# A decoder kernel: the same steps in a new order on all five queues

## The chip, the cores and the metric
The kernel runs on one core of a Trainium2 chip. The metric is the time of one execution in device microseconds (us); three runs of the kernel before took 892.78 to 893.91, median 893.53.

## The reference
The input x is 16 sequences of 256 rows by 256 columns in float32, with a context of the same shape. Three sublayers follow one another, each of the form x = layernorm(x + f(x)).

- A, a scan layer. x is projected to 544 columns, convolved over 4 taps and split into a value, a gate (silu) and 32 scores. The weight of a row is exp(score) times a decay. The value's features are a polynomial times cos and sin of the value by four angles; weight times features are summed along the sequence (a running sum), divided by the running sum of the weights, scaled by the root mean square, multiplied by two small matrices, gated, and projected out.
- B, attention by autocorrelation on the context: Q and K in 16 heads, their circular correlation by Fourier transform, the mean over a head's columns, the 5 largest lags with a softmax over them, V rolled by these lags and summed, and an output projection.
- C, a low-rank expert layer with a router: with Q = x W_Q and K = x W_K, 8 experts of rank 64 multiply Q V by the running sum of K W; a softmax router weights the experts, and U leads back. This is done twice (forward, and with the inverse matrices), and the output is projected by W_O.

The core of C, cut from the reference:
```
xV = einsum('btd,kdr->btkr', Q_side, V);  yW = einsum('btd,kdr->btkr', K_side, W)
prod = xV * cumsum(yW, axis=1)
out = einsum('btkr,kdr->btd', prod * weights[..., None], U) + weights @ b
```

## The kernel before
The 16 sequences go in 8 chunks of two, 512 rows as a tile of 128 partitions by 512. Three chunks are in work at a time: A of chunk i, B of chunk i-1, C of chunk i-2. The work is cut into small steps, such as `a_sums(i, m)` or `c_own(i, j)`: functions of one to some 32 instructions. Each engine's queue (SP for the loads, TensorE, ScalarE, GpSimd, VectorE) is a list of such calls written out in the code, one after the other, and an engine does its list strictly in that order. There is no scheduler at run time: a step begins with waits on the semaphores of the steps that it needs, and its last instruction ticks its own. So a step that waits holds all that is behind it on its queue.

The names that matter here:

- A on TensorE: `a_scores` (L699), `a_project(i, j)` (L709, four parts of the projection), `a_sums(i, m)` (L726, the small matrices, m from 0 to 3, after VectorE's scans of the two units of m), `a_squares(i)` (L739, sums of squares, after the accumulating DMAs that GpSimd issues, L2271, from squares that ScalarE made), `a_out(i, n)` (L751, two halves). On VectorE: `alphas` (L2421 to L2426, once, it waits for the load of alpha, the last of the loads "u"), `a_conv(i, j)` (L2458), `a_scores` (L2476 to L2481), `a_den(i)` (L2490 and L2493, the running sum of the weights), `a_fraction` (L2500), `a_poly` (L2507 and L2510, from the spread scores "per"), `a_moments` (L2520), `a_scan` (L2528), `a_weight` (L2536 and L2538, after `a_squares`), `a_heads(i, h)` (L2545 and L2549, after all sums), `a_residual(i, n)` (L2571 with a layer norm's statistics, after `a_out(i, n)`).
- B: `b_fold` (VectorE, L2580 to L2587, folds context or x for the transform), `b_transform` (TensorE, L769), `b_spectrum(i, name)` (L785), `b_corr`, `b_wt`, `b_wf`, then `b_mix` (VectorE, L2676), `b_back` (ScalarE, TensorE L834 and VectorE L2684), `b_out` (TensorE, L844) and `b_residual` (VectorE, L2691).
- C: `c_running(i, j)` (TensorE, L902, the running sums' product, j from 0 to 7), `c_own(i, j)` (L911, the row's own), `c_scale(i, j)` (VectorE, L2740, the spread weights times the bank of `c_running`), `c_prod(i, j)` (L2748, that times the bank of `c_own`), `c_out` (L927). SP's `spread(i, j)` (L432) broadcasts the router's weights into one of four slots; slot j is free again after `c_prod(i, j - 4)`.

PSUM has eight banks: A uses 0 to 2, B 3 and 4, C 5 to 7, so each step has to wait for the reader of what was in its bank. `c_own(i, 1)` writes the bank of `c_running(i, 0)`, and is free to start after `c_scale(i, 0)`:
```
BANK_C.update({("c", _j): 5 + 2 * _j % 3, ("x", _j): 5 + (2 * _j + 1) % 3})
```
The raw weights come by `load_weights(part)` on SP; `fold` steps (TensorE L603, ScalarE) multiply some of them together while chunk 0 is in A. ScalarE's functions need one of three tables, and each change of table is an ACT_TABLE_LOAD.

Of the kernel before, what the change touches and what calls it, by code (L numbers as in the profile page):

```python
# [195 lines left out]
def decoder_kernel(nc, x, ctx_in, out_proj, wq, bq, wk, bk, wv, bv, wo, bo, f_q, f_k, f_ot, f_invt, v_fwd,  # L196
# [3 lines left out]
    with ctx:  # L200
# [177 lines left out]
        def _(sp):  # L378
# [128 lines left out]
            load_residual(4)
            spread(2, 6)
            spread(2, 7)
            spread_factor(4, 0)  # L510
            spread_factor(4, 1)
            spread_scores(5, 0)
            load_ctx(5)
            load_x(6)
            spread_scores(5, 1)
            spread(3, 1)
            spread(3, 0)
            store(2, 0)
            load_x(7)
            spread(3, 5)  # L520
            store(2, 1)
            spread(3, 2)
            spread(3, 3)
            load_residual(5)
            spread(3, 4)
            spread(3, 6)
# [3 lines left out]
            load_ctx(6)  # L530
            spread_scores(6, 1)
            spread_scores(6, 0)
            store(3, 0)
            store(3, 1)
            spread(4, 0)
            spread(4, 4)
            spread(4, 1)
            spread(4, 2)
            spread(4, 3)
            spread(4, 6)  # L540
            spread(4, 7)
            spread(4, 5)
            spread_factor(6, 0)
            spread_factor(6, 1)
            store(4, 0)
            load_residual(6)
            spread_scores(7, 1)
            spread_scores(7, 0)
            load_residual(7)
            store(4, 1)  # L550
            spread(5, 0)
            spread(5, 3)
            spread(5, 1)
            spread(5, 4)
            spread(5, 5)
            spread(5, 2)
            load_ctx(7)
            spread(5, 6)
            spread(5, 7)
# [12 lines left out]
            spread(7, 0)  # L572
            spread(7, 1)
            spread(7, 2)
            spread(7, 6)
            spread(7, 5)
            store(6, 0)
            spread(7, 3)
            spread(7, 4)
            spread(7, 7)  # L580
# [15 lines left out]
        def _(pe):  # L596
# [361 lines left out]
            a_project(0, 2)  # L958
            a_project(0, 3)
            fold(0)  # L960
# [9 lines left out]
            fold(10)  # L970
            fold(11)
            a_sums(0, 0)
            fold(12)
            fold(13)
            a_sums(0, 1)
            fold(14)
            fold(15)
            fold(16)
            fold(17)
# [18 lines left out]
            a_project(1, 2)  # L998
            a_project(1, 3)
            b_transform(0, "xf", 0)  # L1000
            b_transform(0, "xf", 1)
            b_spectrum(0, "qa")
            b_spectrum(0, "qb")
# [19 lines left out]
            c_transpose(0, 0)  # L1023
            a_out(1, 0)
            c_transpose(0, 1)
            a_out(1, 1)
            c_hidden(0, 0)
            c_hidden(0, 1)
            a_project(2, 1)
            c_hidden(0, 2)  # L1030
            c_hidden(0, 3)
            c_own(0, 0)
            c_logits(0)
            b_transform(1, "xf", 0)
            b_transform(1, "xf", 1)
            c_turn(0)
            a_project(2, 2)
            a_project(2, 3)
            c_weights(0)
            b_spectrum(1, "qa")  # L1040
            b_spectrum(1, "qb")
            c_running(0, 0)
            c_running(0, 1)
            b_spectrum(1, "kb")
            b_spectrum(1, "ka")
            c_own(0, 1)
# [1325 lines left out]
        def _(dve):  # L2372
# [1055 lines left out]
```

How the kernel before makes its waits and increments, by code:

```python
            def load_x(i):  # L383
                if i > 1:
                    sp.wait_ge(*PE_A.at(i - 2, "zs"))
                    sp.wait_ge(*PE_A.at(i - 2, "z", 3))
                sp.dma_start(xt[i % 2][:, :, :], x_t[i]).then_inc(xa_in[i % 2], 16)
# [6 lines left out]
            def spread_scores(i, h):  # L394
                if not is_first(i):
                    sp.wait_ge(*VEC_A.at(i - 1, "g", h))
                sp.wait_ge(*ACT_A.at(i, "exp"))
                for k, quarter_ in halves(h):
                    if h and k:
                        continue
                    rows_ = slice(0, P) if h else slice(k * H, (k + 1) * H)
                    for b in range(SEQ):
                        per_channel(per[rows_, h, :], zs, quarter_ * H // HD, b).then_inc(spread_p[h], 16)
# [1 line left out]
            def spread_factor(i, h):  # L405
                sp.wait_ge(*ACT_A.at(i, "f"))
                sp.wait_ge(*ACT_A.at(i, "cos", UNITS - 1))
                for b in range(SEQ):
                    per_channel(frac[:, h, :], den, h * P // HD, b).then_inc(spread_f[h], 16)
# [1 line left out]
            def load_residual(i):  # L411
                if not is_first(i):
                    sp.wait_ge(*PE_B.at(i - 1, "xf", 1))
                sp.dma_start(xs_a[:, :, :], rows(x, i)).then_inc(xr_in, 16)
# [1 line left out]
            def load_ctx(i):  # L416
                if not is_first(i):
                    sp.wait_ge(*PE_B.at(i - 1, "cf", 1))
                sp.dma_start(cin[:, :, :], rows(ctx_in, i)).then_inc(ctx_loaded, 16)
```

## Time and profile before
| | |
|---|---|
| runs | 893.91, 892.78, 893.53 us (median 893.53) |
| the profiled execution | 892.9 us, of which the span of the trace is 891.1 |
| TensorE busy | 823.9 us, 92% of the span |
| VectorE busy | 754.2 us, 85% |
| ScalarE busy | 488.0 us, 55% |
| GpSimd busy | 98.0 us, 11% |
| mean granted clock of TensorE | 0.973 |

A share of busy time is a mean over the whole span. The kernel has a head, in which only A of chunk 0 and the folds run, a long middle, in which three chunks overlap, and a tail with C of chunk 7 alone, so the stretches are read one by one. A float32 matmul of the program has two records in the trace, so counts there are twice those of the order. In brackets a timeline says how long an engine stood idle ahead of an instruction and which engine's result ended that.

### The profile page before, as it was taken

How to read it: one execution, taken by the hardware profiler on the slowest of the kernel's cores; microseconds unless marked ns; L12 is line 12 of the kernel's file. 1: busy time of each engine (PE TensorE's matmuls, PEld its weight loads, DVE VectorE, ACT ScalarE, POOL GpSimd, SP SyncE). 2: the span in 40 equal slices, each digit the busy share in tenths (PEclk: the TensorE clock that was granted, in tenths of full speed). 3: DMA queues.
4: the chain of work that ended last, by engine and by line, in shares of the span. 5: the costliest groups of instructions: out<-in, count | busy, mean ns of one | idle time of the engine just before them, and what ended most of it. 6: DMA issues, size and time to landing. Idle time of an engine off the chain costs nothing.

```text
span 891.1 us, 11684 instructions
## 1 busy us (share of the span) xinstructions
PE 823.9 (92%) x4040; PEld 489.4 (55%) x4040; DVE 754.2 (85%) x1351; ACT 488.0 (55%) x774; POOL 98.0 (11%) x164
## 2 busy tenths in 40 slices
PE   6886738999999999999999999999999999997996
PEld 3343515564755566565666475555656475656453
DVE  7987998899989998899989999899999996384133
ACT  4964763774558553866377545955395655202300
POOL 2021012000120012001120012001200022001000
PEclk9998968999999999999999999999999999999899
DMA  9475035232634343153622562234515251410040
GB/s 299 126 141 118 0 72 119 72 83 48 131 59 137 86 86 61 25 142 71 118 64 68 130 119 53 55 83 95 107 26 128 59 109 23 95 24 1 1 118 24
DMA packets 45968, 75.18 MB, mean 84 GB/s; under 512 B 4819, under 2 KB 28630, under 8 KB 45910
## 3 DMA queue, kind: packets, MB, share of 16 engines
q1 hardware_dynamic: 38998, 49.27, 22.3%
q0 software_dynamic: 6912, 25.17, 14.4%
q8 instruction: 33, 0.54, 0.3%
q14 instruction: 25, 0.20, 0.1%
HBM read 19.90 MB, written 4.19 MB: 27 GB/s over the span
## 4 chain that ended last, share of the span: by engine, by line
PE 48%; DVE 30%; DMA 8%; issue 8%; ACT 4%; SPq 1%; POOL 1%; ACTq 0%; DVEq 0%; POOLq 0%
DVE sc L2528 7%; PE ps L902 7%; DMA acc<-sq 7%; PE ps L911 7%; PE ps L867 6%; PE ps L785 5%; DVE sc L2520 4%; PE ps L709 4%; PE ps L751 3%; PE ps L927 3%; PE ps L726 3%; PE ps L769 2%; DVE zc L2458 2%; PE ps L844 2%; DVE frac L2500 2%
## 5 line engine op out<-in xcount | busy, mean ns | idle before, releaser
L2528 DVE TENSOR_TENSOR_SCAN sc<-mask,sc 128x1024 f32<-128x1024 bf16 x64 | 144.3, 2276 | 0.1
L911 PE MATMUL ps<-x2t,mv 128*128 128x512 f32 x256 | 119.0, 597 | 0.2
L902 PE MATMUL ps<-cum,mw 128*128 128x512 f32 x256 | 117.8, 596 | 0.6 <-DVE prod L2748 0.5
L927 PE MATMUL ps<-up,prod 128*128 128x256 f32 x512 | 115.3, 382 | 0.1
L927 PEld LDWEIGHTS ps<-up,prod 128*128 128x128 f32 x512 | 96.0, 190 | 17.6 <-issue 5.2
L2271 POOL DMA_DIRECT2D acc<-sq x48 | 42.3, 923 | 504.3 <-ACT sq L1570 491.5
L1570 ACT ACTIVATE sq<-sc 128x1024 f32<-128x1024 f32 x48 | 50.0, 1051 | 63.3 <-DVE sc L2528 45.0
L911 PEld LDWEIGHTS ps<-x2t,mv 128*128 128x128 f32 x256 | 47.4, 190 | 57.7 <-issue 51.1
L2520 DVE TENSOR_TENSOR sc<-sc,g 128x1024 f32<-128x1024 f32 x64 | 76.4, 1212 | 3.2 <-ACT sc L1554 3.0
L902 PEld LDWEIGHTS ps<-cum,mw 128*128 128x128 f32 x256 | 47.1, 190 | 55.0 <-issue 48.7
L2458 DVE SCALAR_TENSOR_TENSOR zc<-ps,cst,zc 128x510 f32<-128x510 f32 (+2 forms) x96 | 70.7, 744 | 6.6 <-ACT zc L1484 4.3
L709 PE MATMUL ps<-xt,win 128*128 128x512 f32 x128 | 64.9, 640 | 4.4 <-DVE zc L2458 2.7
L726 PE MATMUL ps<-sc,wy 64*64 64x512 f32 x512 | 64.6, 627 | 4.8 <-DVE sc L2528 4.8
L2740 DVE TENSOR_TENSOR wb<-wb,ps 128x512 f32<-128x512 f32 x64 | 42.4, 677 | 27.1 <-DMA wb<-wT 22.9
L1438 ACT ACT_TABLE_LOAD x49 | 62.9, 1283 | 1.6 <-PEq L3415 0.7
L867 PE MATMUL ps<-x2t,mr 128*128 128x512 f32 x128 | 59.2, 614 | 0.8 <-ACT x2t L1621 0.8
L2748 DVE TENSOR_TENSOR prod<-wb,ps 128x512 f32<-128x512 f32 x64 | 42.6, 677 | 14.7 <-PE ps L911 14.1
L1679 ACT ACTIVATE prod<-x,rsc 128x256 f32<-128x256 f32 x32 | 17.2, 590 | 61.5 <-POOL rsc L2248 53.8
L1598 ACT ACTIVATE qkv<-ps 128x512 f32<-128x512 f32 x48 | 27.5, 590 | 41.7 <-PE ps L785 35.5
L1543 ACT ACTIVATE hq<-frac 128x512 f32<-128x512 f32 x64 | 40.0, 625 | 17.4 <-DVE frac L2500 17.2
L1536 ACT ACTIVATE hq<-zc,cst 128x512 int32<-128x512 f32 x64 | 44.4, 715 | 6.0 <-DVE zc L2458 5.4
L2500 DVE SCALAR_TENSOR_TENSOR frac<-zc,cst,hq 128x512 f32<-128x512 f32 x64 | 46.4, 741 | 1.4 <-ACT hq L1536 1.4
(226 smaller groups left out, 1357.5 us busy)
## 6 DMA issues: line engine op xcount, KB each, us to landing
acc<-sq POOLq DMA_DIRECT2D x48, 512.0 KB, 4.5
wb<-wT SPq DMA_DIRECT2D x64, 256.0 KB, 3.7
xt<-in_x_t_dram SPq DMA_DIRECT2D x8, 512.0 KB, 5.7
cin<-in_ctx_dram SPq DMA_DIRECT2D x8, 512.0 KB, 5.3
frac<-den SPq DMA_DIRECT2D x32, 128.0 KB, 3.7
xs_a<-in_x_dram SPq DMA_DIRECT2D x8, 512.0 KB, 5.5
out_dram<-prod SPq DMA_DIRECT2D x16, 256.0 KB, 4.0
per<-zs SPq DMA_DIRECT2D x32, 64.0 KB
```

The costliest lines, as they stand in the source:

```text
L709: last = mm(o, win[:, t, j * P:(j + 1) * P], xt[i % 2][:, t, :], start=(t == 0), stop=(t == DT - 1))
L726: last = mm(ps[dst, BANK_A[("Y", r)], :], wy[src, 1 - c, m, :], sc[src, (2 * m + h) % 4, c, :], start=(m == 0 and c == 0), stop=(m == M - ...
L867: last = mm(o, mr[:, t, br, r * P:(r + 1) * P], x2t[:, t, :], start=(t == 0), stop=(t == 1))
L902: last = mm(o, mw[:, t, br, c:c + P], cum[:, t, :], start=(t == 0), stop=(t == 1))
L911: last = mm(o, mv[:, t, br, c:c + P], x2t[:, t, :], start=(t == 0), stop=(t == 1))
L927: return mm(o, prod[:, j, q * P:(q + 1) * P], up[:, j, :], start=(j == 0 and q % 2 == 0), stop=stop)
L1438: act.preload_act_table_set(name)
L1570: A(dst, sc[:, u % 4, :, :], ACT.Square, scale=1.0 / math.sqrt(2.0 * HD * M))\
L2458: STT(o[:, :, s:L], z[:, :, 0:L - s], cw[:, j, tap:tap + 1], o[:, :, s:L], ALU.mult, ALU.add)\
L2500: STT(frac[:, u % 2, :], zc[:, h, :], thn[:, h, m:m + 1], kturn[:, u % 2, :], ALU.mult, ALU.subtract)\
L2520: TT(sc[:, s, :, :], sc[:, s, :, :], g[:, h, :].unsqueeze(1).broadcast_to([P, 2, T]), ALU.mult)\
L2528: V.tensor_tensor_scan(flat, mask[:, 0:2 * T], flat, 0.0, ALU.mult, ALU.add)\
```

## The change
Each of the five lists has the same calls before and after (143 on SP, 473 on TensorE, 538 on ScalarE, 96 on GpSimd, 562 on VectorE), with the same functions and constants; only their order is new. Nearly all of the lists' stretches are touched, most calls by a few places. On SP, loads move ahead of spreads: "r" from the eleventh place to the first, "rest" ahead of the first score spreads, the contexts and residuals earlier. Two calls of ScalarE in chunk 1 have changed places so that there are 51 table loads where there were 49. The diff, cut to the places that are spoken of below (SP's start and its spreads of chunk 6; TensorE from chunk 0 to 1 and in chunk 6; ScalarE's squares of chunk 2; VectorE's start):
```
+            load_weights("r")
             load_weights("u")
             load_weights("turn")
             load_weights("out")
             load_weights("v")
+            load_weights("rest")
+            spread_scores(0, 1)
             spread_scores(0, 0)
-            spread_scores(0, 1)
-            load_x(1)
             load_weights("w")
             load_weights("x")
-            load_weights("rest")
-            load_weights("r")
+            load_x(1)
+            load_residual(0)
             load_ctx(0)
             spread_factor(0, 0)
...
-            spread(6, 2)
+            store(5, 0)
+            store(5, 1)
             spread(6, 0)
             spread(6, 1)
-            store(5, 0)
-            store(5, 1)
+            spread(6, 5)
+            spread(6, 2)
+            spread(6, 4)
             spread(6, 3)
-            spread(6, 5)
-            spread(6, 4)
...
+            a_squares(0)
+            a_project(1, 0)
             a_sums(0, 2)
             a_sums(0, 3)
-            a_squares(0)
-            a_project(1, 0)
-            b_transform(0, "cf", 0)
-            b_transform(0, "cf", 1)
...
             b_spectrum(7, "va")
             c_running(6, 1)
-            b_spectrum(7, "vb")
             c_own(6, 1)
             c_running(6, 2)
+            b_spectrum(7, "vb")
+            c_own(6, 2)
             c_running(6, 3)
-            c_own(6, 2)
             c_own(6, 3)
+            c_own(6, 4)
...
+            a_squares(2, 2)
+            b_spectrum(1, "va")
+            a_angles(2, 5)
+            a_squares(2, 3)
+            b_exp(1)
             a_turns(2, 7)
-            b_exp(1)
-            a_squares(2, 2)
-            a_squares(2, 3)
...
             a_scores(0)
             alphas()
-            a_den(0)
             a_conv(0, 0)
...
```

TensorE, from the end of chunk 0's A to chunk 1. L603 are the folds, L726 is `a_sums`, L739 `a_squares(0)`, L709 `a_project(1, j)`, L769 the transform of chunk 0's context, L699 `a_scores(1)`, L751 `a_out(0, n)`. Before:
```order
L603 MATMUL ps<-wos,lg 1x256 x2
L726 MATMUL ps<-sc,wy 64x512 x16
L739 MATMUL ps<-acc,cst 32x256 x8
L709 MATMUL ps<-xt,win 128x512 x2
L769 MATMUL ps<-fdft,cin 128x2x64 x8
L699 MATMUL ps<-xt,win 32x256 x4
L751 MATMUL ps<-wopj,zc 128x256 x8
L709 MATMUL ps<-xt,win 128x512 x6
```
Now:
```order
L603 MATMUL ps<-wos,lg 1x256 x2
L739 MATMUL ps<-acc,cst 32x256 x8
L709 MATMUL ps<-xt,win 128x512 x2
L726 MATMUL ps<-sc,wy 64x512 x16
L699 MATMUL ps<-xt,win 32x256 x4
L751 MATMUL ps<-wopj,zc 128x256 x8
L709 MATMUL ps<-xt,win 128x512 x4
L769 MATMUL ps<-fdft,cin 128x2x64 x8
L709 MATMUL ps<-xt,win 128x512 x2
```
The 16 matmuls of `a_sums(0, 2)` and `(0, 3)` have gone from ahead of the squares to behind the first projection of chunk 1, and the transform has gone from behind it to behind two more projections and `a_out`.

VectorE, the residuals of chunk 0 (L2571 with the statistics L2556 to L2563). Before, the second residual follows the first at once:
```order
L2571 TENSOR_TENSOR xs_a<-xs_a,ps 128x512
L2556 BN_STATS sta<-xs_a 128x6 x2
L2558 COPY seen<-sta 128x1
L2560 BN_AGGR mvra<-sta 128x2 x2
L2562 TENSOR_SCALAR rsa<-mvra 128x2
L2563 TENSOR_SCALAR rsa<-mvra 128x2
L2571 TENSOR_TENSOR xs_a<-xs_a,ps 128x512
```
Now `a_den(1)` (L2490 and L2493), which stood behind `b_fold(1, "cf")` some 60 us later, is between them:
```order
L2571 TENSOR_TENSOR xs_a<-xs_a,ps 128x512
L2556 BN_STATS sta<-xs_a 128x6 x2
L2558 COPY seen<-sta 128x1
L2560 BN_AGGR mvra<-sta 128x2 x2
L2562 TENSOR_SCALAR rsa<-mvra 128x2
L2563 TENSOR_SCALAR rsa<-mvra 128x2
L2490 SCALAR_TENSOR_TENSOR den<-mask,zs 64x256
L2493 TENSOR_SCALAR den<-den 64x256
L2571 TENSOR_TENSOR xs_a<-xs_a,ps 128x512
```
The rest around it is as it was. `b_fold(1, "cf")` itself has moved behind `b_back(0)` and `a_weight(1)`.

TensorE, C of chunk 6 with B of chunk 7: L785 is `b_spectrum(7, "va")` and then "vb", L902 `c_running(6, j)`, L911 `c_own(6, j)`. Before:
```order
L785 MATMUL ps<-wvs,spec 128x256 x4
L902 MATMUL ps<-cum,mw 128x512 x2
L785 MATMUL ps<-wvs,spec 128x256 x4
L911 MATMUL ps<-x2t,mv 128x512 x2
L902 MATMUL ps<-cum,mw 128x512 x4
L911 MATMUL ps<-x2t,mv 128x512 x4
L902 MATMUL ps<-cum,mw 128x512 x4
```
Now:
```order
L785 MATMUL ps<-wvs,spec 128x256 x4
L902 MATMUL ps<-cum,mw 128x512 x2
L911 MATMUL ps<-x2t,mv 128x512 x2
L902 MATMUL ps<-cum,mw 128x512 x2
L785 MATMUL ps<-wvs,spec 128x256 x4
L911 MATMUL ps<-x2t,mv 128x512 x2
L902 MATMUL ps<-cum,mw 128x512 x2
L911 MATMUL ps<-x2t,mv 128x512 x4
L902 MATMUL ps<-cum,mw 128x512 x4
```
"vb" stood between `c_running(6, 1)` and `c_own(6, 1)`; now it is behind `c_running(6, 2)`, and `c_own(6, 2)` is ahead of `c_running(6, 3)`.

## Rows read from the trace of the kernel before
**Rows 1.** Busy time by stretch; windows view, its first line names the columns.
```profile
core 0: us, PE busy (x) PEld busy (x) DVE busy (x) ACT busy (x) POOL busy (x), PEclk, DMA share, GB/s
...
59.40:86.00 26.60, 18.68 (x98) 9.57 (x97) 19.42 (x49) 11.45 (x18) 2.39 (x5) 0.87 0.56 122
86.00:156.00 70.00, 45.41 (x285) 27.13 (x283) 65.81 (x97) 40.31 (x65) 8.58 (x12) 0.83 0.33 67
156.00:740.00 584.00, 577.47 (x2939) 345.76 (x2938) 554.27 (x977) 359.72 (x561) 68.16 (x107) 1.00 0.39 85
```

**Rows 2.** Timeline, TensorE, chunk 6 (start us, us, engine line op, count).
```profile
769.58 1.88 PE L902 MATMUL ps<-cum,mw 128*128 128x512 f32 x4
771.30 1.89 PE L785 MATMUL ps<-wvs,spec 128*128 128x256 f32 x8
...
774.74 3.60 PE L902 MATMUL ps<-cum,mw 128*128 128x512 f32 x8
778.17 3.60 PE L911 MATMUL ps<-x2t,mv 128*128 128x512 f32 x8
```

**Rows 3.** Timeline, the issues of SyncE for the loads "r".
```profile
25.48 0.39 SPq L439 DMA_DIRECT2D x2t<-in_L_ffn_router_w_dram  x1
25.92 0.47 SPq L439 DMA_DIRECT2D w2t<-in_r_w2t_dram  x1
```

**Rows 4.** Timeline, VectorE, first wait (in brackets: idle before, releaser).
```profile
12.57 0.06 DVE L2421 MEMSET acol<- 128x1 f32 x1 [0.85 <-DMA acol<-in_L_ffn_alpha_bi_dram]
...
13.44 0.68 DVE L2490 TENSOR_TENSOR_SCAN den<-mask,zs 64x256 f32<-64x256 bf16 x1
...
14.15 0.28 DVE L2493 TENSOR_SCALAR den<-den 64x256 f32<-64x256 f32 x1
```

**Rows 5.** The spreads of weights, line 432: issue ns, landing.
```profile
L432 SPq DMA_DIRECT2D wb<-wT x64: 529/550/1453, 182.9 to 860.8; - x64
...
DMA to landing us min/median/max: 2.9/3.7/7.2
```

**Rows 6.** Timeline, TensorE, chunk 0 to 1.
```profile
59.76 3.66 PE L726 MATMUL ps<-sc,wy 64*64 64x512 f32 x32
...
70.59 2.16 PE L769 MATMUL ps<-fdft,cin 128*128 128x128 f32 x16
75.33 1.06 PE L699 MATMUL ps<-xt,win 128*32 128x256 f32 x8 [2.59 <-DVE zc L2549]
77.41 3.34 PE L751 MATMUL ps<-wopj,zc 128*128 128x256 f32 x8 [1.02 <-DVE zc L2549]
81.62 1.97 PE L751 MATMUL ps<-wopj,zc 128*128 128x256 f32 x8 [0.87 <-DVE xs_a L2571]
```

**Rows 7.** Timeline, VectorE, heads and residuals of chunk 0.
```profile
74.59 0.69 DVE L2549 TENSOR_TENSOR zc<-zc,ps 128x512 f32<-128x512 f32 x1
...
80.78 0.69 DVE L2571 TENSOR_TENSOR xs_a<-xs_a,ps 128x512 f32<-128x512 f32 x1 [1.28 <-PE ps L751]
...
83.62 0.69 DVE L2571 TENSOR_TENSOR xs_a<-xs_a,ps 128x512 f32<-128x512 f32 x1 [0.75 <-PE ps L751]
```

**Rows 8.** Windows view of two stretches; PEclk is the last but two.
```profile
67.60:71.00 3.40, 3.40 (x6) 1.42 (x5) 0.93 (x2) 0.66 (x3) 0.00 (x0) 0.50 0.38 49
77.80:81.20 3.40, 2.95 (x8) 1.78 (x6) 2.01 (x5) 1.65 (x3) 0.00 (x0) 0.51 0.02 5
```

**Rows 9.** Timeline, VectorE, first residual of B, chunk 0.
```profile
149.51 0.69 DVE L2691 TENSOR_TENSOR x<-x,ps 128x512 f32<-128x512 f32 x1 [1.58 <-PE ps L846]
```

**Rows 10.** Page, part 5: table loads (busy, mean ns, idle before).
```profile
L1438 ACT ACT_TABLE_LOAD x49 | 62.9, 1283 | 1.6 <-PEq L3415 0.7
```

**Rows 11.** Lines view, TensorE, 156 to 740 us.
```profile
L739 PE MATMUL ps<-acc,cst 128*32 128x256 f32 x96 | 7.3, 389 | 1.6 <-DMA acc<-sq 1.4
```

**Rows 12.** Lines view, VectorE, 156 to 740 us.
```profile
L2740 DVE TENSOR_TENSOR wb<-wb,ps 128x512 f32<-128x512 f32 x48 | 31.6, 675 | 1.7 <-DMA wb<-wT 1.6
```

**Rows 13.** Timeline, VectorE, first scaling of chunk 6.
```profile
772.03 0.69 DVE L2740 TENSOR_TENSOR wb<-wb,ps 128x512 f32<-128x512 f32 x1 [9.84 <-DMA wb<-wT]
```

More of the change, by code:

```diff
@@ L507, in _ @@
             load_residual(4)
+            store(1, 0)
+            store(1, 1)
+            spread(2, 5)
             spread(2, 6)
@@ L572, in _ @@
             spread(7, 0)
+            spread(7, 2)
             spread(7, 1)
-            spread(7, 2)
-            spread(7, 6)
[L576 to L580, printed above, removed]
+            spread(7, 4)
+            spread(7, 5)
+            spread(7, 3)
+            spread(7, 7)
+            store(6, 0)
+            spread(7, 6)
             store(6, 1)
@@ L978, in _ @@
             fold(16)
+            a_sums(0, 1)
             fold(17)
@@ L1070, in _ @@
             a_sums(2, 2)
+            a_sums(2, 3)
             b_out(1, 0)
             b_out(1, 1)
-            a_sums(2, 3)
             a_project(3, 0)
@@ L1124, in _ @@
             b_back(2)
+            a_project(4, 0)
             a_sums(3, 2)
-            a_project(4, 0)
             a_sums(3, 3)
@@ L1163, in _ @@
             c_own(2, 3)
+            a_sums(4, 0)
             c_running(2, 4)
+            c_running(2, 5)
+            a_sums(4, 1)
             c_own(2, 4)
-            c_running(2, 5)
             c_own(2, 5)
@@ L1173, in _ @@
             b_wt(3)
-            a_sums(4, 1)
             b_wf(3)
@@ L1217, in _ @@
             a_sums(5, 0)
-            a_sums(5, 1)
+            c_own(3, 2)
             c_own(3, 3)
@@ L1225, in _ @@
             b_corr(4)
+            c_own(3, 6)
             c_running(3, 7)
-            c_own(3, 6)
             c_own(3, 7)
+            a_sums(5, 1)
             b_wt(4)
+            c_out(3, 0)
             b_wf(4)
-            c_out(3, 0)
             c_out(3, 1)
+            a_sums(5, 2)
             b_back(4)
-            a_sums(5, 2)
             a_squares(5)
+            a_sums(5, 3)
             b_out(4, 0)
             b_out(4, 1)
-            a_sums(5, 3)
+            a_project(6, 0)
             b_transform(5, "cf", 0)
-            a_project(6, 0)
             b_transform(5, "cf", 1)
+            a_scores(6)
+            a_out(5, 0)
             c_transpose(4, 0)
-            a_out(5, 0)
             c_transpose(4, 1)
-            a_scores(6)
             a_out(5, 1)
@@ L1288, in _ @@
             a_squares(6)
+            a_sums(6, 2)
             b_back(5)
-            a_sums(6, 2)
             a_sums(6, 3)
+            a_project(7, 0)
             b_out(5, 0)
             b_out(5, 1)
-            a_project(7, 0)
             a_out(6, 0)
@@ L1686, in _ @@
             a_project(0, 2)
+            a_exp(0)
             a_turns(0, 0)
             a_linear(0, 0)
+            fold(0)
+            a_turns(0, 1)
+            a_project(0, 3)
             a_linear(0, 1)
-            a_project(0, 3)
-            fold(0)
             fold(1)
@@ L1788, in _ @@
             b_wt(0)
+            a_squares(1, 4)
             a_squares(1, 5)
+            a_gate(1, 1)
+            a_guard(1)
             a_squares(1, 6)
@@ L1852, in _ @@
             a_squares(2, 7)
+            a_gate(2, 0)
             a_gate(2, 1)
+            b_back(1)
             a_guard(2)
-            b_back(1)
             a_norm(2)
@@ L1929, in _ @@
             c_transpose(2, 1)
+            a_project(4, 0)
+            a_layer(3, 0)
+            a_layer(3, 1)
             a_project(4, 1)
@@ L2793, in _ @@
             a_scan(0, 7)
+            a_den(0)
             biases()
@@ L2802, in _ @@
             a_residual(0, 0)
+            a_den(1)
             a_residual(0, 1)
@@ L2838, in _ @@
             b_mix(0)
-            b_fold(1, "cf")
-            a_den(1)
             b_back(0)
             a_weight(1)
+            b_fold(1, "cf")
             b_residual(0, 0)
@@ L2974, in _ @@
             a_scan(3, 7)
-            b_fold(3, "cf")
             b_apply(2)
@@ L2978, in _ @@
             a_den(3)
+            b_fold(3, "cf")
             a_weight(3)
```

1057 lines of the change are left out of this document (520 added, 537 removed).

## The prediction
> **What bounds the kernel now.** I read the span by stretches first [rows 1]. From 156 to 740 us TensorE is busy 577.47 of 584.00 us, so it is idle 6.5; VectorE is busy 554.27 and idle 29.7. The granted clock there is 1.00. What TensorE does in that stretch is fixed by the work, and the same steps are there before and after, so a new order can give back at most 6.5 us. Whether "busy" means that the engine streams is seen in single rows [rows 2]: four matmuls of 512 columns span 1.88 us, eight span 3.60, and the step after an eight begins 778.17 − 774.74 = 3.43 us later, 0.43 for each; 1.72 us lie between the fours. Steps of three lines follow one another at that pace, with no idle time named between them. So in the middle the end moves only when something in front of TensorE's queue is late. From 59.4 to 156 it is otherwise: TensorE is busy 18.68 of 26.6 and then 45.41 of 70, at a granted clock of 0.87 and 0.83, while VectorE is busy 19.42 and 65.81 [rows 1]. There VectorE's idle times (7.2 and 4.2 us) and the chains that end in them set the pace.
>
> The Trainium skill ("Perfetto Trace Analysis", Identifying the Most-Contended Engine) says that matmul busy time is no good measure for TensorE, and wants weight-load busy time set against the other engines' occupancy. By that rule the middle would belong to VectorE (554.27 of 584, 95%, against weight loads of 345.76, 59%), and I make a rival of it (B). The rows of a matmul each 0.43 us without a gap speak against it.
>
> All sums stand against the profiled execution's 892.9 us; the median of the runs is 893.53, 0.6 higher, so they do not differ by what I can resolve. What can be told from no change is 0.2%, 1.8 us.
>
> **The start: 0.** SP now issues the two loads "r" ahead of "u", whose last DMA brings alpha. In the rows of before they take 25.92 − 25.48 = 0.44 to the next issue and 0.47 more, together 0.9 us [rows 3], so VectorE's wait for alpha grows from 0.85 [rows 4] to about 1.75. Right behind alphas() stood a_den(0), 0.68 + 0.28 = 0.96 us [rows 4], now moved behind the last scan of chunk 0. The first convolution thus starts where it did. At its new place a_den(0) delays the biases by 0.96, but all scans ahead of it have lost that much in front, so they end where they did: 0.9 − 0.96, I take 0. The score spreads now stand behind "r" and "rest", and one chunk's first products stand behind them; VectorE has the convolution of z 3 and two fractions ahead of the first product now. If that cover were short, the price is the difference between a short and a median landing, 3.7 − 2.9 = 0.8 us [rows 5]; I keep ±0.8 for the range.
>
> **Chunk 0 to 1 on TensorE: 0, with +3.4 as the bad end.** Before, a_sums(0,2) and (0,3), 3.66 us for 32 matmuls [rows 6], were done while the squares waited for the accumulating DMA. Now they stand behind a_squares(0) and a_project(1,0). The squares end where they did (the DMA sets that), the projection ends near 70.6, where the transform of the context began (70.59 [rows 6]), and then the sums run 3.66 to about 74.3. VectorE wants them for its second product of the heads, which ran at 74.59 [rows 7]. 74.3 against 74.59 is no cost. The granted clock was half from 67.6 to 71.0 and again from 77.8 to 81.2 [rows 8], the second time after TensorE had stood idle for 2.59 and 1.02 us shortly before [rows 6]. If the lower level holds through the sums they take up to twice as long, and the cost is 3.66 − 0.29 = 3.4. In exchange TensorE is busy up to 74.3, in the time of the 2.59 us, just ahead of a_out(0,0). That step took 3.34 us in the half-clock stretch, where a_out(0,1), the same eight matmuls, took 1.97 [rows 6], and VectorE's residual waited 1.28 us for it [rows 7]. I expect the faster form, which ends the wait of 1.28.
>
> **VectorE, a_den(1): −0.75.** It stood between b_fold(1,cf) and b_back(0) and now stands between a_residual(0,0) and (0,1), where VectorE waited 0.75 us for a_out(0,1) [rows 7]; of its 0.96 us 0.75 is thus hidden. With the wait of 1.28 gone VectorE is up to 1.28 + 0.75 = 2.0 us ahead at chunk 1's first moments. Of that, not all arrives. From b_mix(0) to the first residual of B there is a chain over ScalarE, TensorE and back, with a wait of 1.58 us at its end [rows 9], and what a_den(1) and b_fold(1,cf) filled in it is work moved elsewhere: b_fold now fills the later wait, and the chain itself is as long as before. Up to the chain the lead is 2.0, and the losses on the way (other waits of VectorE for ScalarE and TensorE, 4.2 us in the stretch 86 to 156) eat part; I take half, **−1.1** for the head. ScalarE loads its tables twice more in chunk 1, 1.28 us each [rows 10]; it is busy 40.31 of 70 us in that stretch [rows 1], which hides them, and where they fall into a chain that VectorE waits for they cost up to 2.6. The ends: −4 is the two waits and half of the 4.2 us that VectorE idles from 86 to 156 (2.0 + 2.1), and +3 is the half clock's 3.4, less what is then left of the gains.
>
> **The middle: −1.0.** TensorE's idle time there is 6.5 us in all [rows 1], and the largest named piece is a_squares with 1.6 us, 1.4 of it for the accumulating DMA [rows 11]. In the new order ScalarE does the squares of units 2 and 3 of chunk 2 earlier, so that the accumulating DMAs start earlier; that removes one wait of about 1. The earlier squares cost ScalarE nothing, which is busy 359.72 of 584 us there [rows 1]. The other 5 us are many small waits, and each step that is moved can lose or win one of them. The ends are −6.5, all of it gone, and a new wait per period (rival C). VectorE's scalings of the middle waited only 1.7 us for all 48 [rows 12], so there is little evidence of a transfer just in time.
>
> **Chunk 6, with chunk 7's B: +0.9.** TensorE did running(6,1), then the spectrum vb of chunk 7, then own(6,1). Now own(6,1) is directly behind running(6,1). It overwrites the bank of running(6,0), which is free when VectorE's first scaling is done, and this one ran 772.03 to 772.72, kept by the DMA of the weights' spread (VectorE had waited 9.84 us for it [rows 13]). TensorE is through with running(6,1) at 771.30 [rows 2]. So own(6,1) would wait 772.72 − 771.30 = 1.4. SP issues that spread first now instead of second, which is worth one issue, 0.55 us [rows 5]: 1.4 − 0.55 = **+0.9**, from 0 (if the first spread lands by the median 3.7 less the shortest 2.9, 0.8 earlier still) to +1.4. The spectrum vb is then done later, but nothing in the stretch lacks it. From 800 on the order of TensorE is the same, and I cost the rest at 0.
>
> **The sum.** 892.9 + 0 − 1.1 − 1.0 + 0.9 = 891.7.
>
> **Rivals.**
> A, the forecast: small sums of either sign, the streams in the middle remain full. 891.7; its own range is 888 to 895 (the head's −4, or its +3, in place of −1.1).
>
> B, the middle gives back most of what it has: the queues are rearranged in every chunk, and each idle piece has a new neighbour. For it: each of the named waits is under 1.7 us and most steps have been moved. Against it: 6.5 us over 584 are 1.1%, what is left of many orders' losses, and of the places that I could name the new order reaches one. With 5 of the 6.5 gone, the head −1.1 and the tail 0 this is 892.9 − 6.1 = 886.8. If TensorE's rows could close up further, its far end would be VectorE's work, 892.9 − 29.7 = 863.2; of B's chance I give 0.02 to anything under 880, since the rows of 0.43 us bear that out nowhere. The Trainium skill's rule above is what would make this end likely.
>
> C, slower: VectorE becomes the late one in the middle because of SP. SP's queue is strict; in the new order loads of x, context and residual and the spreads of scores and weights stand in other places, each behind its own wait. VectorE's idle time per period is 29.7 / 6 = 4.95 us. A spread takes a median of 3.7 us to land [rows 5]. One that is late by a whole landing is absorbed, two in one period (7.4) are not: 2.45 us for each period pass to TensorE. In three of six periods 892.9 − 0.2 (head and tail) + 7.35 = 900.0, in one 895.2; I price it at 898. It decides from the first such period on, as 2.45 is over 1.8. For it: in the tail exactly this wait lasted 9.84 us [rows 13]. Against it: 1.7 us for 48 scalings in the middle [rows 12].
>
> **How the numbers follow.** A 0.45, B 0.20, C 0.35. A's middle is 891.7, on the boundary of 893.5 − 1.8: of its 0.45 I give 0.20 to faster, 0.21 to the same, 0.04 to slower. B is faster. C is 0.32 slower and 0.03 within the bound. That makes faster 0.40, same 0.24, slower 0.36. For 8 in 10 the range has to take in most of B and C: 884 (B with another 3 of the head's −4) to 900 (three periods of C). The prediction is A's time.
>
> **What would show it.** Right: in the changed profile the first convolution begins near 14.4; a_out(0,0) takes about 2 us and not 3.3; VectorE's wait between the two residuals of chunk 0 is gone; the heads' second product is near 74.6; TensorE's idle time in the middle remains between 4 and 8 us; an idle time of about 0.9 before L911 in chunk 6 with the scaling as releaser. Wrong: a half clock in the sums of chunk 0 (then the head is later by 3); idle time of TensorE before L902, L911 or L927 repeated from chunk to chunk with VectorE as releaser, VectorE in turn waiting for wb (C); or under 2 us idle in all of the middle (B).

## The result, and the profile after

The changed kernel takes 901.79 us (median of 6 runs, 900.43 to 904.23), against 893.59 for the kernel before (6 runs): 1.0089 times as long, with a 95% interval of 1.007 to 1.0107. It is slower by 8 us, where 1 to 2 us less were forecast, and it lies above the range. The profiled execution took 900.43 us, its span is 898.6: 7.5 us over that of before, which is what the profile has to account for.

The same stretches as in [rows 1], in the windows view of the changed kernel:
```profile
59.40:86.00 26.60, 18.23 (x87) 7.61 (x86) 19.49 (x45) 10.63 (x17) 3.47 (x5) 0.87 0.41 83
86.00:156.00 70.00, 46.51 (x289) 28.86 (x289) 63.24 (x92) 42.23 (x66) 7.04 (x9) 0.78 0.34 70
156.00:740.00 584.00, 572.81 (x2899) 343.02 (x2898) 549.25 (x952) 356.30 (x554) 65.40 (x104) 1.00 0.39 84
```
In the middle TensorE is idle 584.00 − 572.81 = 11.2 us, where it was 6.5, and VectorE 584.00 − 549.25 = 34.8, where it was 29.7. The windows are the same times and not the same work, so a kernel that is late does less in them. By the time of 156 us VectorE is already behind: it was busy 63.24 us from 86 to 156, against 65.81.

What TensorE waits for in the middle is in the lines view, the row that answers to [rows 11]:
```profile
L739 PE MATMUL ps<-acc,cst 128*32 128x256 f32 x96 | 7.9, 410 | 6.5 <-DMA acc<-sq 6.4
```
a_squares waited 1.4 us for the accumulating DMAs before and waits 6.4 us now. The row of VectorE's scalings, on which rival C hung, has hardly moved from [rows 12]:
```profile
L2740 DVE TENSOR_TENSOR wb<-wb,ps 128x512 f32<-128x512 f32 x48 | 32.0, 676 | 2.1 <-DMA wb<-wT 2.0
```

The largest of these waits is in chunk 3. Timeline of TensorE, before and then after (in brackets the idle time ahead and its releaser):
```profile
337.29 0.81 PE L927 MATMUL ps<-up,prod 128*128 128x256 f32 x3
338.03 1.40 PE L739 MATMUL ps<-acc,cst 128*32 128x256 f32 x16
339.36 1.98 PE L834 MATMUL ps<-fidft,qkv 64*64 64x128 f32 x64
```
```profile
338.62 0.64 PE L739 MATMUL ps<-acc,cst 128*32 128x256 f32 x8 [0.37 <-DMA acc<-sq]
341.13 1.08 PE L739 MATMUL ps<-acc,cst 128*32 128x256 f32 x8 [1.87 <-DMA acc<-sq]
342.14 3.08 PE L834 MATMUL ps<-fidft,qkv 64*64 64x128 f32 x64
```
The 16 matmuls that ran in one piece are now cut in two by a wait. What follows is slower too: the 64 small matmuls of b_back take 3.08 us for 1.98. The windows view of the changed kernel has the reason; the granted clock is the last number but two:
```profile
338.00:341.10 3.10, 0.89 (x10) 0.19 (x8) 1.95 (x4) 1.70 (x2) 0.00 (x0) 0.99 0.86 169
341.10:345.20 4.10, 4.07 (x73) 3.09 (x73) 2.78 (x9) 0.83 (x2) 0.00 (x0) 0.59 0.02 4
```
After 3.1 us in which TensorE was busy for 0.89, the clock is at the lower of its two levels (1.2 GHz) for most of the next 4.1 us. So a wait of 2.2 us cost 3.3: 5.0 us more of waiting in the middle, and 3.08 − 1.98 = 1.1 for the clock, are 6.1 of the 7.5 us. The rest is near the 1.5 us by which the head of this execution is late (shown further down).

Why the DMAs are late is on ScalarE and GpSimd. Of eight units of a chunk, units 0 and 1 are written to the two halves of an accumulator, and the other six are added in three rounds of two DMAs: 2 and 3, then 4 and 5, then 6 and 7. ScalarE's squares of a round go to the buffer that the DMA of the round before has to have read, and a DMA waits for the one before on its half. The squares (L1570) and b_exp (L1604) on ScalarE in chunk 3, before and after:
```profile
303.54 1.04 ACT L1570 ACTIVATE acc<-sc 128x1024 f32<-128x1024 f32 x1
304.48 1.99 ACT L1570 ACTIVATE sq<-sc 128x1024 f32<-128x1024 f32 x2
...
313.44 1.06 ACT L1570 ACTIVATE sq<-sc 128x1024 f32<-128x1024 f32 x1 [4.04 <-DMA acc<-sq]
...
317.46 0.51 ACT L1604 ACTIVATE cor<-cor,sm 32x256 f32<-32x256 f32 x1
```
```profile
312.74 0.51 ACT L1604 ACTIVATE cor<-cor,sm 32x256 f32<-32x256 f32 x1 [5.76 <-DVE sm L2624]
...
315.09 1.04 ACT L1570 ACTIVATE sq<-sc 128x1024 f32<-128x1024 f32 x1
...
317.69 1.04 ACT L1570 ACTIVATE sq<-sc 128x1024 f32<-128x1024 f32 x1
...
326.83 2.00 ACT L1570 ACTIVATE sq<-sc 128x1024 f32<-128x1024 f32 x2 [4.90 <-DMA acc<-sq]
332.72 1.06 ACT L1570 ACTIVATE sq<-sc 128x1024 f32<-128x1024 f32 x1 [3.88 <-DMA acc<-sq]
335.18 1.06 ACT L1570 ACTIVATE sq<-sc 128x1024 f32<-128x1024 f32 x1 [1.40 <-DMA acc<-sq]
```
Before, squares 2 and 3 were done at 306.5 and squares 4 at 314.5, ahead of b_exp(2). Now b_exp(2) is ahead of all of them, and ScalarE stands idle for 5.76 us ahead of it, until VectorE has what it needs. All three rounds then come in a row. Squares 4 wait 4.90 us for the first round, squares 6 wait 3.88 and squares 7 1.40 for the second. The issues on GpSimd (L2271), after:
```profile
319.03 1.79 POOL L2271 DMA_DIRECT2D acc<-sq  x2 [56.51 <-ACT sq L1570]
328.18 1.81 POOL L2271 DMA_DIRECT2D acc<-sq  x2 [7.36 <-ACT sq L1570]
334.07 0.86 POOL L2271 DMA_DIRECT2D acc<-sq  x1 [4.08 <-ACT sq L1570]
336.53 0.86 POOL L2271 DMA_DIRECT2D acc<-sq  x1 [1.60 <-ACT sq L1570]
```
Squares 2 end at 316.13, but the first issue is at 319.03: GpSimd's list now has unit 3 ahead of unit 2, so unit 2 waits for squares 3. The pair then goes out together, and unit 2, which is second in it, has landed only when squares 4 start at 326.83, 7.8 us after the first issue; the median from issue to landing is 4.5 us. In the old list the first three of the chunk were units 2, 4, 3, and unit 2 went alone. Unit 3 stands ahead of unit 2 newly in chunks 1, 3, 4 and 5; in chunks 2 and 7 it did so before as well.

### The profile page after: what moved, and what is told of

It is laid out like the page before. It is cut to its first block, busy times and chain, and to the rows that moved or that the text cites. A ratio compares the mean times of both kernels' runs of the same rounds, so it can differ in the third digit from the quotient of the medians.

```text
span 898.6 us, 11686 instructions
## 1 busy us (share of the span) xinstructions
PE 826.1 (92%) x4040; PEld 491.1 (55%) x4040; DVE 754.7 (84%) x1351; ACT 489.7 (54%) x776; POOL 95.7 (11%) x164
## 3 DMA queue, kind: packets, MB, share of 16 engines
HBM read 19.90 MB, written 4.19 MB: 27 GB/s over the span
## 4 chain that ended last, share of the span: by engine, by line
PE 46%; DVE 21%; DMA 13%; issue 11%; ACT 7%; POOL 1%; SPq 1%; ACTq 0%; POOLq 0%; DVEq 0%
DMA acc<-sq 12%; PE ps L902 7%; PE ps L911 6%; PE ps L867 6%; PE ps L785 5%; PE ps L709 4%; DVE sc L2528 3%; PE ps L927 3%; PE ps L726 3%; PE ps L751 3%; DVE zc L2458 3%; DVE sc L2520 2%; PE ps L769 2%; PE ps L844 2%; ACT sq L1570 2%
## 5 line engine op out<-in xcount | busy, mean ns | idle before, releaser
L911 PE MATMUL ps<-x2t,mv 128*128 128x512 f32 x256 | 118.1, 599 | 0.4 <-DVE wb L2740 0.4
L902 PE MATMUL ps<-cum,mw 128*128 128x512 f32 x256 | 118.3, 598 | 0.1
L2271 POOL DMA_DIRECT2D acc<-sq x48 | 42.0, 925 | 512.3 <-ACT sq L1570 512.2
L911 PEld LDWEIGHTS ps<-x2t,mv 128*128 128x128 f32 x256 | 46.8, 190 | 59.8 <-issue 48.5
L902 PEld LDWEIGHTS ps<-cum,mw 128*128 128x128 f32 x256 | 46.9, 190 | 57.0 <-issue 49.5
L1570 ACT ACTIVATE sq<-sc 128x1024 f32<-128x1024 f32 x48 | 50.1, 1051 | 48.6 <-DMA acc<-sq 33.1
L726 PE MATMUL ps<-sc,wy 64*64 64x512 f32 x512 | 64.9, 630 | 3.0 <-DVE sc L2528 3.0
L709 PE MATMUL ps<-xt,win 128*128 128x512 f32 x128 | 63.2, 625 | 3.8 <-DVE zc L2458 2.0
L1554 ACT ACTIVATE sc<-hq,quarter 128x512 f32<-128x512 f32 x64 | 45.3, 708 | 0.0
```

Source lines behind the costliest of these rows:

```text
L709: last = mm(o, win[:, t, j * P:(j + 1) * P], xt[i % 2][:, t, :], start=(t == 0), stop=(t == DT - 1))
L726: last = mm(ps[dst, BANK_A[("Y", r)], :], wy[src, 1 - c, m, :], sc[src, (2 * m + h) % 4, c, :], start=(m == 0 and c == 0), stop=(m == M - ...
L902: last = mm(o, mw[:, t, br, c:c + P], cum[:, t, :], start=(t == 0), stop=(t == 1))
L911: last = mm(o, mv[:, t, br, c:c + P], x2t[:, t, :], start=(t == 0), stop=(t == 1))
L1570: A(dst, sc[:, u % 4, :, :], ACT.Square, scale=1.0 / math.sqrt(2.0 * HD * M))\
```

## The experiments

Each list can be cut: for a time t, "the new order up to t" takes from each of the five lists what had begun by t, and what is left follows in the other kernel's order.

**Head or middle.** head_after has the new order up to 157.5 us and the old one from there, head_before the reverse. The edit is the cut of the five lists.

> All five queues have the new order for every step that began before 157.5 us in the changed kernel's trace, and the old order from there. Theory S (the loss is TensorE's wait for the accumulating DMAs at a_squares of chunks 3, 4, 6 and 7, in the middle; the head costs only its 1.5 us): 895.1 us. Rival H (the late head shifts the phase of all that follows and is the cause of the later waits): 899 to 902.

> The old order for every step that began before 156 us in the trace of before, and the new order from there. Theory S: 901.8 - 1.5 = 900.3 us. Rival H: about 893.6 to 895, since the middle then starts in time.

Measured: head_after 895.77 us, 1.0022 (1.0006 to 1.0039) times before; head_before 900.33, 1.0067 (1.0049 to 1.0084). The new middle costs 6.0 us behind the old head (4.4 to 7.5), and H falls; the new head costs about 2.0 us (0.5 to 3.5).

**The third round taken out.** Units 6 and 7 are not accumulated:
```
-                    pool.wait_ge(added[h], 16 * ((M - 1) * i + m - 1))
+                    pool.wait_ge(added[h], 16 * ((M - 2) * i + m - 1))
...
-            a_accumulate(0, 6)
-            a_accumulate(0, 7)
```
(the same count in ScalarE's and TensorE's waits, and in all eight chunks).

> The kernel before without the accumulation of the squares of units 6 and 7 (the third of three rounds in each half, 16 of 48 accumulating DMAs; the root mean square lacks a quarter of its terms). TensorE then waits for two rounds only. Theory S: the kernel before loses 1.4 us there in the middle and about 3 in the head, so 890 to 893. Rival D (VectorE being late is the cause, and the DMA is only the last in a chain): the same here.

> The changed kernel without the accumulation of the squares of units 6 and 7, as in the run before. Theory S: the 6.4 us of waits before a_squares in the middle go, and the half clock behind one of them: 893 to 895.5, within 3.5 us of its counterpart. Rival D: the wait moves to the next step that needs VectorE, and the gap to its counterpart stays 6 to 8 us.

> The old order up to 156 us and the new one from there, without the accumulation of the squares of units 6 and 7. If the third round of the accumulating DMAs is all that the new order loses after the head (theory S): 890.3 us as the kernel before without it, or up to 1 us over. Rival: part of the 7 us of head_before has another cause, 892.5 or more.

Measured: 890.33 for noacc_before, 892.71 for noacc_after, 890.89 for head_before_noacc. Taking the round out gives the kernel before 3.0 us and the changed one 9.1; the gap of 8 is down to 2.4, about what the head costs. With the old head (head_before_noacc) 0.6 us are left. In noacc_after TensorE waits for no accumulation in the middle:
```profile
L739 PE MATMUL ps<-acc,cst 128*32 128x256 f32 x96 | 6.4, 385 | 0.0
```
Theory S holds: after the head, what the new order loses is the wait for the last accumulations. Rival D would have had the wait turn up elsewhere and the gap stay at 6 to 8. Why the last round is late these runs do not say: without it TensorE waits neither for the DMAs of units 6 and 7 nor for VectorE's scans of them.

**Whose order makes the round late.** fix_pool takes the changed kernel and swaps six pairs in GpSimd's list. Four are of the change; the pairs of chunks 2 and 7 stood with unit 3 first in the kernel before, too, so this is more than the old order. One of the six is
```
-            a_accumulate(3, 3)
             a_accumulate(3, 2)
+            a_accumulate(3, 3)
```
and fix_act moves ScalarE's squares as well:
```
+            a_squares(3, 2)
+            a_squares(3, 3)
             b_exp(2)
...
+            a_squares(4, 3)
             b_exp(3)
```

> The changed kernel with GpSimd issuing the accumulation of unit 2 ahead of unit 3 in each chunk (six pairs swapped back, nothing else). Theory S1 (in chunk 3 the DMA of unit 2 waits behind that of unit 3, whose squares are late on ScalarE, and the whole chain of three rounds is late by it): the waits of 1.87 us at a_squares(3) and the half clock after it go (3.1 us), 0.9 of the 1.84 at a_squares(4): 897.5 to 898.5 us. Rival S2 (the place of ScalarE's squares behind b_exp is the cause, GpSimd's order hardly matters): 901.

> As fix_pool, and ScalarE does squares 2 and 3 of chunk 3, 3 of chunk 4 and 3 of chunk 6 ahead of the b_exp that waits for VectorE, and squares 5 of chunk 6 ahead of two gates. Theory S1: another 0.5 to 1 us at a_squares(4) and 1 us at a_squares(6): 896 to 897.5. Rival S2: the whole gain of 4 to 5 us comes here and not in fix_pool: 896.5 to 897.5 with fix_pool at 901. Rival D (VectorE's last scans stand too late, so any order of the squares ends as late): both within 1 us of the changed kernel.

Measured: fix_pool 897.49 us, 1.0058 (1.0038 to 1.0078) times before; fix_act 897.56, 1.005 (1.003 to 1.0071). The six swaps alone give back 3 to 4 of the 8 us (by the ratios and by the medians), and ScalarE's moves add nothing that can be measured: TensorE's waits at a_squares in the middle are 4.2 us in fix_pool's trace and 2.7 in fix_act's, but those at c_running and at L857 (c_transpose) grow from 1.0 to 2.4. fix_pool's timeline of TensorE shows the gain in chunk 3:
```profile
340.50 0.64 PE L739 MATMUL ps<-acc,cst 128*32 128x256 f32 x8
341.87 0.64 PE L739 MATMUL ps<-acc,cst 128*32 128x256 f32 x8 [0.73 <-DMA acc<-sq]
342.44 1.98 PE L834 MATMUL ps<-fidft,qkv 64*64 64x128 f32 x64
```
The wait is down from 2.24 to 0.73 us, and b_back is back at full clock: 1.98 for 3.08. The 0.73 that is left is VectorE's: its last scan of the chunk ends at 335.60, squares 7 start at once (335.64), and their DMA is issued at 336.99, too late for 341.2.

**GpSimd's new list by itself**, in the kernel before.

> The kernel before with the GpSimd list of the changed one, nothing else. Theory S1: the squares of units 2 and 3 follow one another on ScalarE there in chunks 3 and 6, so the swap costs at most 1 us in those; in chunk 4 unit 2's accumulation waits 9 us for unit 3's squares but lands before squares 4 need it at 421.3, or just late: 893 to 895. Rival S3 (GpSimd's order by itself is harmful): 896 or more.

The run takes over the whole list, with three more swaps beside those of units 2 and 3 (two of layer norm steps of B and C, and units 6 and 7 of chunk 5). Measured: 903.69 us, 1.0117 (1.0098 to 1.0137). That is no less than the whole change (1.007 to 1.0107), and S1's 893 to 895 was wrong; S3 holds. But TensorE's wait at a_squares is not what grew. The waits of TensorE from 156 to 748 us in this run:
```profile
PE ps L817 <- ACT wtt L1609: 3.2, 4, 2.0
PE ps L806 <- DVE cor L2649: 2.9, 2, 2.5
PE ps L739 <- DMA acc<-sq: 1.4, 2, 1.1
```
Its ScalarE row in chunk 3 shows how (timeline):
```profile
317.67 1.06 ACT L1570 ACTIVATE sq<-sc 128x1024 f32<-128x1024 f32 x1 [5.90 <-DMA acc<-sq]
...
321.70 0.51 ACT L1604 ACTIVATE cor<-cor,sm 32x256 f32<-32x256 f32 x1
```
In the old list of ScalarE squares 4 are ahead of b_exp(2). They start at 317.67 instead of 313.44, since the pair of units 3 and 2 went out together (309.15) where unit 2 had gone alone at 305.83, and b_exp starts at 321.70 instead of 317.46. VectorE's weights and TensorE's b_wt (L806) and b_wf (L817) are behind b_exp. So the same late round costs at another place: in the old order at b_wt and b_wf, in the new one at a_squares. In the middle these two waits are 4.5 us longer than before, and b_wt(0), beside chunk 1's A, waits 11.4 us for 9.4; together that is 6.5 of the 10.3 us by which the span is longer, and the rest was not followed.

**The rest of the wait filled.** hb_fix has the old head, both fixes, and one step of TensorE ahead of a_squares in four chunks:
```
+            a_sums(4, 2)
             a_squares(4)
-            a_sums(4, 2)
```

> The old order up to 156 us and the new one from there, with GpSimd's unit 2 ahead of unit 3, ScalarE's squares ahead of b_exp as in fix_act, and TensorE's a_squares of chunks 3, 4, 6 and 7 one step later (behind b_back(2) or a_sums(i,2)), which fills the 0.7 to 0.8 us that were left of the wait. Theory S: 900.3 less the 4.3 of fix_pool, less 2 for the step that fills: 893 to 895. Rival: the later a_squares makes a_weight on VectorE late by as much, 896.

Measured: 897.57 us, 1.0038 (1.0025 to 1.005). The expectation of 893 to 895 fails. TensorE waits no more at a_squares of chunks 3, 4, 6 and 7: of the 6.1 us that head_before waits there in the middle 0.7 are left, in chunk 5. But its other waits grow by 4.5 us (from 6.0 to 10.5, from 156 to 760 us). One of them is the rival's: a_project(4,0), now right behind a_squares(3), waits for VectorE's a_weight, which comes after the squares:
```profile
342.28 1.98 PE L709 MATMUL ps<-xt,win 128*128 128x512 f32 x4 [1.00 <-DVE den L2538]
```
That the others (1.24 us at b_out of chunk 5, 0.97 at a c_running of chunk 5) come from the later a_squares was not shown.

**Two of the new order's moves by themselves**, in the kernel before. A third edit goes with them that is not of the new order: GpSimd accumulates unit 2 of chunk 2 ahead of unit 3.
```
+            a_den(1)
             a_residual(0, 1)
...
+            a_squares(2, 2)
+            a_squares(2, 3)
             b_exp(1)
...
+            a_accumulate(2, 2)
             a_accumulate(2, 3)
-            a_accumulate(2, 2)
```

> The kernel before with two moves of the new order alone: a_den(1) between the two residuals of chunk 0, and squares 2 and 3 of chunk 2 ahead of b_exp(1) with unit 2's accumulation first. Theory: 0.75 us at the residual and 1.0 at a_squares(2) are won: 891.6. Rival: both gains are lost by the next wait: 893.3.

Measured: 893.5 us, 1.0004 (0.9993 to 1.0016): no change. The wait of 0.75 us at the second residual is gone, and VectorE loses 0.81 us soon after to the score spreads. The wait at a_squares(2) is not gone at all. TensorE at the second half of a_squares(2), in the kernel before and in best1:
```profile
242.24 0.64 PE L739 MATMUL ps<-acc,cst 128*32 128x256 f32 x8 [1.06 <-DMA acc<-sq]
```
```profile
242.62 0.64 PE L739 MATMUL ps<-acc,cst 128*32 128x256 f32 x8 [1.19 <-DMA acc<-sq]
```
The first round goes out at 210.75 instead of 220.08, but the later ones do not follow it: squares 4 start at 228.19 (227.95 before), squares 6 wait 3.89 us (3.88) for the DMA of the round before, and squares 7 1.41 us (1.41).

**The head.**

> head_after (the new order up to 157.5 us, the old from there) with a_sums(0,2) and (0,3) put back ahead of a_squares(0) on TensorE. Theory P (in the head TensorE's 5.9 us of idle time ahead of the squares, and the half clock that follows, cost the 2.4 us of head_after): 893.4, with a smaller spread of the runs. Rival Q (the spread scores that VectorE waits for, and SP's order, cost them): 895.8.

> The kernel before with the new order of SP's list for its first 24 calls, nothing else: r ahead of u, rest ahead of the score spreads, x and residual ahead of the contexts. Rival Q: 895 to 896. Theory P: 893.4, with VectorE waiting about 1 us for alpha at the start, where a_den(0) still fills 0.96 behind it: up to 894.4.

> head_after with one move undone on VectorE: b_fold(1,cf) again ahead of b_back(0), in whose wait of 2.8 us it fits. Theory V: 1.0 us less than head_after, 894.8. Rivals: 895.8.

h_sums edits TensorE's list of head_after, h_fold VectorE's:
```
+            a_sums(0, 2)
+            a_sums(0, 3)
             a_squares(0)
             a_project(1, 0)
-            a_sums(0, 2)
-            a_sums(0, 3)
...
+            b_fold(1, "cf")
             b_back(0)
             a_weight(1)
-            b_fold(1, "cf")
```
Measured: h_sums 894.73 us, 1.001 (1.0001 to 1.002); before_head_sync 895.83, 1.0021 (1.0009 to 1.0032); h_fold 895.08, 1.0025 (1.0011 to 1.0039). SP's new order alone makes the kernel before as slow as head_after, which speaks for Q; but h_sums has that order too and lies at half of it, and its interval meets that of head_after. h_fold's ratio is that of head_after, so theory V has no support. The intervals are as wide as what they should tell apart.

Three more put one whole list of the head back to the old order.

> head_after (the new order up to 157.5 us, the old from there; +2.0 us against before) with VectorE's whole list as before. Theory V (the head's loss is VectorE's new order: its lead is lost in waits of 1.16 us for the score spreads, 0.85 for the spectra and 2.8 at b_back(0), where nothing stands in the wait any more): 893.5. Rival T (TensorE's order) or A (ScalarE's): stays at 895 to 896.

> head_after with TensorE's whole list as before. Rival T (TensorE stands idle for 5.9 us ahead of a_squares(0), and the half clock after it falls on other steps): 893.5. Theory V or A: stays at 895 to 896.

> head_after with ScalarE's whole list as before, without the two more table loads of 1.28 us in chunk 1. Rival A: 893.5. Theory V or T: stays at 895 to 896.

Measured: 913.8, 901.5 and 904.56 us, 1.0225, 1.0103 and 1.0128 times before. All expectations fail: each mixture is far worse than either of its parents. In h_vec the accumulations are late once more (TensorE's waits from 60 to 165 us; 5.6 us in head_after):
```profile
PE ps L739 <- DMA acc<-sq: 10.1, 3, 6.4
```
That is a part of the 18 us by which h_vec is slower than head_after; the rest was not followed. So these three do not say which queue costs the head its 2 us. That stays open.

## Why the prediction was wrong

The step that failed is the middle's −1.0, with its sentence that earlier accumulating DMAs remove "one wait of about 1", and with "each step that is moved can lose or win one of them" as all that was said of the other chunks. The middle cost 6.0 us instead (head_before; 9.1 − 3.0 = 6.1 by the runs without the third round; 5.0 of wait and 1.1 of clock by the trace).

The step fails even in chunk 2, for which it was made. best1 has that move, and a_squares(2) waits 1.19 us there, for 1.06: what it waits for is the third round, and that one hangs on squares 4 to 7 and not on squares 2 and 3. In the changed kernel a_squares(2) does run in one piece, but by luck:
```profile
242.61 1.35 PE L739 MATMUL ps<-acc,cst 128*32 128x256 f32 x16
```
TensorE is there 2.06 us later than before (242.61 for 240.55), after a late head and a new wait of 0.61 us at b_back, while the last DMA is issued only 0.8 later (238.43 for 237.64).

In chunk 3 ScalarE's squares moved behind b_exp, and in chunks 1, 3, 4 and 5 GpSimd's unit 3 went ahead of unit 2. I followed neither. I had the row: with 1.6 us a_squares was, beside L817 with as much, the largest named wait of the middle. What it called for was the same question for every chunk: when does the last of three rounds land, if each waits for the one before and a landing takes 4.4 us or more? With unit 2 first on GpSimd 3 to 4 of the 6 us come back (fix_pool); that ScalarE's order costs anything at the end was not shown (fix_act).

Of the whole miss, 9.4 us from the −1.2 of the sum to +8.2, the middle is about 7.0 and the head 3.1 (−1.1 forecast, +2.0 measured); chunk 6 goes the other way with 0.9.

Rival C had the right sign, and with 898, or 900 at its far end, it was nearer than the forecast, but in the wrong place: the spreads of weights are not late (2.0 us for 48). As in C, a DMA behind a strict queue is late; but the queue is GpSimd's, the transfer the accumulation, and TensorE waits for it directly and not by way of VectorE's slack. No sentence of mine named that. By the Trainium skill's rule ("Perfetto Trace Analysis", Identifying the Most-Contended Engine) VectorE, busy 549.25 of the 584 us against weight loads of 343.02, would be the engine to look at in the middle. This change does not decide on the rule: the idle time of TensorE and of VectorE in the middle rose by the same 5 us (6.5 to 11.2, and 29.7 to 34.8). What speaks against it here are [rows 2], where TensorE's matmuls follow one another at 0.43 us.

**The start, 0**: inside its ±0.8, with one term too large. VectorE waits 1.07 us for alpha instead of 0.85, 0.2 more and not 0.9: alpha is issued 1.0 us later (5.21 for 4.19) but is there only 0.28 later (12.85 for 12.57). So the first convolution begins at 13.72, earlier than the 14.4 that I gave, since a_den(0) no longer stands there.

**Chunk 0 to 1 on TensorE, 0 and the faster a_out**: right in this execution. The rows that answer to [rows 6], from the timeline of TensorE after:
```profile
64.62 1.08 PE L739 MATMUL ps<-acc,cst 128*32 128x256 f32 x8 [2.84 <-DMA acc<-sq]
66.70 3.78 PE L709 MATMUL ps<-xt,win 128*128 128x512 f32 x4 [1.00 <-DVE den L2538]
70.41 4.13 PE L726 MATMUL ps<-sc,wy 64*64 64x512 f32 x32
75.42 1.06 PE L699 MATMUL ps<-xt,win 128*32 128x256 f32 x8 [0.89 <-DVE zc L2549]
77.50 1.97 PE L751 MATMUL ps<-wopj,zc 128*128 128x256 f32 x8 [1.02 <-DVE zc L2549]
```
The sums end at 74.5 (74.3 forecast) and a_out(0,0) takes 1.97 us, not 3.34. The faster form was luck in part: in the profile of head_after, whose lists are the same up to here, a_out(0,0) takes 3.60 us, and VectorE's first residual waits 1.55 us for it.
```profile
76.65 3.60 PE L751 MATMUL ps<-wopj,zc 128*128 128x256 f32 x8 [1.02 <-DVE zc L2549]
```

**a_den(1) and the head's −1.1**: the place was right, the size wrong. VectorE's rows after, to compare with [rows 7]:
```profile
74.68 0.69 DVE L2549 TENSOR_TENSOR zc<-zc,ps 128x512 f32<-128x512 f32 x1 [0.45 <-PE ps L726]
...
79.52 0.68 DVE L2571 TENSOR_TENSOR xs_a<-xs_a,ps 128x512 f32<-128x512 f32 x1
...
82.42 0.67 DVE L2571 TENSOR_TENSOR xs_a<-xs_a,ps 128x512 f32<-128x512 f32 x1
...
86.25 0.75 DVE L2510 SCALAR_TENSOR_TENSOR g<-g,dw,per 128x512 f32<-128x512 f32 x1 [1.16 <-DMA per<-zs]
```
Both waits at the residuals are gone and the second begins 83.62 − 82.42 = 1.2 us earlier. Four microseconds later nearly all of it is lost to one wait of 1.16 us for the score spreads, which come no earlier than before (SP issues the first at 80.11, for 80.02). I had written that half of the lead would go; nothing of it arrived, and at b_mix(0) VectorE is 0.56 us late. Behind it stand two more waits:
```profile
146.42 0.69 DVE L2684 TENSOR_TENSOR spec<-ps,qkv 128x512 f32<-128x512 f32 x1 [2.81 <-ACT qkv L1615]
...
148.80 0.42 DVE L2536 TENSOR_TENSOR den<-ps,den 64x256 f32<-64x256 f32 x1 [1.09 <-PE ps L739]
...
151.03 0.69 DVE L2691 TENSOR_TENSOR x<-x,ps 128x512 f32<-128x512 f32 x1
```
The 2.81 is the place that b_fold(1,cf) and a_den(1) filled before, as forecast. The 1.09 is again a_squares, of chunk 1; it holds b_fold(1,cf), and the residual of B begins at 151.03 for 149.51. The head is 1.5 us late in this execution. In that of head_after, with the same lists, the same residual begins at 149.14, 0.4 us early, and that execution (892.01 us) is the shortest of head_after's 12: what the head costs differs from one execution to the next, and the 2.0 us are what its 12 runs come to.

**Chunk 6, +0.9**: too much. c_own(6,1) begins at 779.21, right behind c_running(6,1), and the scaling that frees its bank ended at 779.16 (timelines of TensorE and VectorE):
```profile
777.42 1.88 PE L902 MATMUL ps<-cum,mw 128*128 128x512 f32 x4
779.21 1.98 PE L911 MATMUL ps<-x2t,mv 128*128 128x512 f32 x4
```
```profile
778.47 0.69 DVE L2740 TENSOR_TENSOR wb<-wb,ps 128x512 f32<-128x512 f32 x1 [9.60 <-DMA wb<-wT]
```
The cost is under 0.1, the end of 0 that I had given. From the router's columns (L892) to c_running(6,1) TensorE took 5.84 us in both traces (763.74 to 769.58, and 771.58 to 777.42), but the scaling began 6.89 us behind L892 instead of 8.29. The spread was issued first (775.32) and had landed 3.15 us later: the 0.55 us of one issue and the 0.8 of a short landing both came.

## What to carry to other kernels

Where engines run strict lists, follow a moved step to every chain that it feeds, in every repetition: a chain of dependent DMAs (here three rounds of 4.4 us or more) has to be counted back from the step that waits for the last one, and starting its first link earlier gains nothing while a later link hangs on something else. A lead that is won at one wait is worth nothing unless the next operand comes earlier too; a_den(1) emptied the wait that it was meant for, and the end did not move. Lists that were ordered together are one thing: of five runs in which one list, or its start, was exchanged for one that is good in its own set, four ended 8 to 21 us above the kernel before.

## What the runs showed of the hardware

Of two accumulating DMAs of 512 KB that GpSimd issued one right behind the other, the second had landed 7.8 us after the first issue (319.03 to 326.83), where the median of one is 4.5. The granted clock differs between executions of the same order: from 94.0 to 97.4 us it was 0.50 in the profile of the changed kernel and 1.00 in that of head_after, which has the same lists there. head_after's 12 runs spread from 892.0 to 898.5 us; that the clock is the reason was not shown. The lower clock that followed a wait of 2.2 us in chunk 3 (TensorE busy for 0.89 of 3.1) cost 1.1 us more, half of the wait. A wait of 1.84 us in chunk 4 was followed by no such drop: the stretch from 360 to 460 us was granted 1.00.
